# h1 split before its transpose, staged and transposed by DMA; four stage slots, an early bias, two banks for transposed scores

**Trace summary.** The page is one execution under the profiler, slowest core; times in us unless marked ns, Lnnn a source line. Parts: engine busy times, 40 slices in busy tenths (PEclk is TensorE's granted clock), DMA queues, the critical chain, the costliest instruction groups (busy, mean ns, idle before and its releaser), DMA issues.

```text
span 1858.7 us, 23633 instructions
## 1 busy us (share of the span) xinstructions
PE 1816.0 (98%) x8710; PEld 867.5 (47%) x8710; DVE 981.0 (53%) x2067; ACT 657.5 (35%) x1062; POOL 67.6 (4%) x80
## 2 busy tenths in 40 slices
PE   6999979999999999999999999999899999999999
PEld 3444534444444444444444444444444444444444
DVE  7766465565556556667676887766761212200000
ACT  3322454444444445544554545554530000000000
POOL 0000000000000000000000000000000000000000
PEclk9999989999999999999999999999999999999999
DMA  5102176666677777887889999999989966744300
GB/s 180 48 32 74 63 178 172 158 181 179 171 175 183 197 182 180 192 215 191 222 206 222 233 233 260 253 253 255 251 196 241 268 188 169 201 107 115 105 17 23
DMA packets 531896, 323.85 MB, mean 174 GB/s; under 512 B 411216, under 2 KB 468560, under 8 KB 521552
## 3 DMA queue, kind: packets, MB, share of 16 engines
q1 hardware_dynamic: 531792, 322.51, 67.8%
HBM read 142.08 MB, written 79.69 MB: 119 GB/s over the span
## 4 chain that ended last, share of the span: by engine, by line
PE 84%; DVE 5%; DMA 4%; ACT 3%; issue 3%; SPq 0%; POOL 0%; DVEq 0%; ACTq 0%; POOLq 0%
PE banks L1060 29%; PE banks L1146 27%; PE banks L1192 24%; PE banks L1066 4%; DMA arena<-shared 2%; ACT probs L583 1%; DVE shared L722 1%; DMA x_sb<-in_x 1%; ACT shared L613 1%; DVE probs L873 1%; DVE probs L881 1%; DVE shared L855 0%; DVE stats L742 0%; ACT shared L577 0%; DMA scores_scratch<-scoresT_sb 0%
## 5 line engine op out<-in xcount | busy, mean ns | idle before, releaser
L1146 PE MATMUL banks<-s_hi,arena 128*128 128x512 f16 x2048 | 630.0, 380 | 0.0
L1146 PE MATMUL banks<-s_lo,arena 128*128 128x512 f16 x1024 | 388.7, 380 | 0.0
L1146 PEld LDWEIGHTS banks<-s_hi,arena 128*128 128x128 f16 x2048 | 200.6, 98 | 232.9 <-issue 1.5
L613 ACT ACTIVATE shared<-probs 128x512 f16<-128x512 f32 x237 | 147.2, 625 | 249.9 <-DMA arena<-shared 225.0
L722 DVE SCALAR_TENSOR_TENSOR shared<-probs,shared 128x512 f16<-128x512 f32 x237 | 165.8, 703 | 119.5 <-ACT shared L613 119.4
L1060 PE MATMUL banks<-gT_hi 128*128 128x512 f16 x576 | 219.1, 380 | 0.0
L1060 PE MATMUL banks<-gT_lo,gT_hi 128*128 128x512 f16 x576 | 219.1, 380 | 0.0
L1060 PE MATMUL banks<-gT_hi,gT_lo 128*128 128x512 f16 x576 | 219.1, 380 | 0.0
L1027 DVE TENSOR_TENSOR s_lo<-s_lo,probs 128x512 f32<-128x512 f32 x32 | 22.1, 692 | 366.1 <-ACT s_lo L691 366.1
L873 DVE CUSTOM_DVE_ANT_0 probs<-banks,shared 128x512 f32<-128x512 f32 x144 | 98.9, 691 | 195.0 <-PE banks L1060 192.6
L1192 PE MATMUL banks<-gT_hi,arena 128*128 128x512 f16 x512 | 194.0, 379 | 0.0
(11 more groups left out here) (95 smaller groups left out, 1648.8 us busy)
## 6 DMA issues: line engine op xcount, KB each, us to landing
arena<-in_adj SPq DMA_DIRECT2D x64, 1024.0 KB, 6.1
adj_scratch<-shared SPq DMA_DIRECT2D x128, 256.0 KB, 5.5
scores_scratch<-scoresT_sb SPq DMA_DIRECT2D x112, 256.0 KB, 2.3
probs<-scores_scratch SPq DMA_DIRECT2D x112, 256.0 KB, 3.7
s_lo<-in_adj SPq DMA_DIRECT2D x16, 1024.0 KB, 5.6
arena<-in_x SPq DMA_DIRECT2D x8, 1024.0 KB, 5.3
x_sb<-in_x SPq DMA_DIRECT2D x32, 256.0 KB, 3.9
x_scratch<-x_sb SPq DMA_DIRECT2D x32, 256.0 KB, 5.8
```

What stands on the lines that cost most here:

```text
L613: nc.scalar.activation(stage[slot][:, 0], probs[:, c * CW:(c + 1) * CW], ACT.Copy, scale=P_SCALE).then_inc(pT_hi_made, 1)
L1146: last = nc.tensor.matmul(att_ps[i % 2], pT[:, c, h, b, :], s[:, j, :], start=(j == 0 and m == 0), stop=(j == TILES - 1 and m == 2))
```

**Starting point.**

| | before |
|---|---|
| time, median of 3 (range) | 1861.09 us (1858.03 to 1862.14) |
| the profiled execution: time, span | 1860.47 us, 1858.7 us |
| PE, DVE, ACT, POOL busy | 98%, 53%, 35%, 4% |
| granted TensorE clock, mean | 0.996 |
| one VectorE add of two 128x512 f32 tiles (L1027) | 692 ns |
| load of an x group, 1 MB, issue to landing | 5.3 us |
| DMA transposes of staged probabilities in 1200 to 1300 us, issue to landing | 5.9 us |

**Reference program.**

```python
h = relu(layernorm(x))
node_att = softmax(h @ node_w, axis=0)
g = h @ edge_w
edge_att = softmax(where(adj > 0, g @ g.T, NEG_BIG), axis=1)
x1 = x + adj * (node_att * edge_att) @ (h @ weight) + bias
h1 = relu(layernorm(x1))
out = x1 + relu((adj @ h1) @ weight1)
```

**Modification.** h1 is made in SBUF as before. ScalarE and VectorE now split it from there into a stage slot, and a DMA transpose on the queue of SyncE brings it into h1T; TensorE's transpose of h1 is gone, and make_y stands most of a row step later. The two stage slots become four, shared by probabilities and h1 (one new tile takes the place of the bias tile; raw scores keep one slot instead of two). The bias is added to x by VectorE in the projection and the sum is stored in DRAM, from where the row steps load it; before, GpSimd added it in each row. Transposed scores alternate between two PSUM banks, one of them that of the transposed h1 before.

```diff
-STAGE, RAW, MOVED = 0, 2, 4
-SLOTS = [[STAGE, STAGE + 1]] * 5 + [[STAGE, STAGE + 1, RAW + 1], [STAGE, STAGE + 1, RAW + 1, MOVED + 1],
-         [STAGE, STAGE + 1, RAW + 1, MOVED + 1, RAW, MOVED]]
+RAW, MOVED = 4, 5
+SLOTS = [[0, 1, 2, 3]] * 6 + [[0, 1, 2, 3, MOVED + 1], [0, 1, 2, 3, MOVED + 1, RAW, MOVED]]
...
+H1_AFTER = 5
...
-        scoresT_ps = banks[:, 3, :]
+        scoresT_ps = [banks[:, b, :] for b in (3, 6)]
         att_ps = [banks[:, b, :] for b in (4, 5)]
-        h1T_ps = banks[:, 6, :]
...
@@ SyncE @@
+            def store_xb(g):
+                sp.wait_ge(xb_made, g * GT + GT)
+                sp.dma_start(xb_dram[g * GT:(g + 1) * GT].rearrange("t p d -> p t d"), xb).then_inc(xb_out, 16)
+
+            for g in range(GROUPS):
+                if g + 2 < GROUPS:
                     sp.wait_ge(h_made, g * GT + GT)
-                    sp.dma_start(xg[:, half_], x_groups[bass.ds(g + 2, 1)].rearrange("o p t d -> (o p) t d")
-                                 ).then_inc(xg_in[half_], 16)
+                store_xb(g)
+                if g + 2 < GROUPS:
+                    sp.dma_start(xg[:, g % 2], x_groups[g + 2]).then_inc(xg_in[g % 2], 16)
...
-                sp.dma_start(x_sb[:, :], x_tiles[i]).then_inc(x_in, 16)
+                sp.dma_start(x_sb[:, :], xb_dram[i]).then_inc(x_in, 16)
...
+            def transpose_h1(i):
+                sp.wait_ge(h1_lo_made, i + 1)
+                wait_from(sp, y_done, i)
+                sp.dma_start_transpose(h1T[:, :, :, :].rearrange("p h k n -> p (h k) n"),
+                                       stage[stages()[i, "h1"][0]].rearrange("p h n -> p (h n)")).then_inc(h1T_in, 16)
...
                     transpose_probs(i, c)
+                    if c == H1_AFTER and i >= 2:
+                        transpose_h1(i - 2)
...
             load_adjT(0, 1, 0, adjT_in_first[1])
+            transpose_h1(TILES - 2)
             next_x(TILES - 1)
             load_adjT(0, 2, 0, adjT_in_first[2])
             sp.wait_ge(att_done, TILES * CHUNKS - CHUNKS // 2)
             load_adjT(0, 3, 0, adjT_in_first[3])
+            transpose_h1(TILES - 1)
...
@@ GpSimd @@
-            def add_bias(i):
-                pool.wait_ge(x_in, i * 16 + 16)
-                nc.gpsimd.tensor_tensor(x_sb[:, :], x_sb[:, :], bias_sb[:, :], ALU.add).then_inc(xb_made, 1)
...
@@ ScalarE @@
-            def h1T_hi_of(i):
-                act.wait_ge(h1T_done, i + 1)
-                nc.scalar.activation(h1T[:, 0].rearrange("p k n -> p (k n)"), h1T_ps, ACT.Relu).then_inc(h1T_hi_made, 1)
+            def h1_hi_of(i):
+                act.wait_ge(h1_made, i + 1)
+                slot = stage_free(i, "h1")
+                nc.scalar.activation(stage[slot][:, 0], h1_sb[:, :], ACT.Relu).then_inc(h1_hi_made, 1)
...
@@ VectorE @@
+            def add_bias(g, slot, t):
+                if isinstance(g, int) and g == 0:
+                    dve.wait_ge(bias_in, 16)
+                else:
+                    dve.wait_ge(xb_out, g * 16)
+                nc.vector.tensor_tensor(xb[:, t], xg[:, slot, t], bias_sb[:, :], ALU.add).then_inc(xb_made, 1)
...
-            def h1T_lo_of(i):
-                dve.wait_ge(h1T_hi_made, i + 1)
-                nc.vector.scalar_tensor_tensor(out=h1T[:, 1].rearrange("p k n -> p (k n)"), in0=h1T_ps, scalar=0.0,
-                                               in1=h1T[:, 0].rearrange("p k n -> p (k n)"),
-                                               op0=ALU.max, op1=ALU.subtract).then_inc(h1T_lo_made, 1)
+            def h1_lo_of(i):
+                dve.wait_ge(h1_hi_made, i + 1)
+                to = stage[stages()[i, "h1"][0]]
+                nc.vector.scalar_tensor_tensor(out=to[:, 1], in0=h1_sb[:, :], scalar=0.0, in1=to[:, 0],
+                                               op0=ALU.max, op1=ALU.subtract).then_inc(h1_lo_made, 1)
...
@@ TensorE @@
-                wait_from(pe, scoresT_made, m)
-                transposed(scoresT_ps, lambda b: raw[:, raw_slot(m), b * P:(b + 1) * P], scoresT_done)
-
-            def transpose_h1(i):
-                pe.wait_ge(h1_made, i + 1)
-                wait_from(pe, h1T_lo_made, i)
-                transposed(h1T_ps, lambda k: h1_sb[:, k * P:(k + 1) * P], h1T_done)
+                wait_from(pe, scoresT_made, m - 1)
+                transposed(scoresT_ps[m % 2], lambda b: raw[:, b * P:(b + 1) * P], scoresT_done)
 
             def make_y(i):
-                pe.wait_ge(h1T_lo_made, i + 1)
+                pe.wait_ge(h1T_in, (i + 1) * 16)
...
-                    if c == 4 and i >= 2:
-                        transpose_h1(i - 2)
-                    if c == 6 and i >= 2:
-                        make_y(i - 2)
+                    if c == 1 and i >= 3:
+                        make_y(i - 3)
```

More of the change, by code:

```diff
@@ L75, in is_moved @@
     return c > i // SUPER
-def raw_slot(m):
-    return m % 2 if RAW + 1 not in SLOTS[moved_at(m) // SUPER] else 0
 def moved_slot(m):
@@ L88, in moved_at @@
     return next(i for i in range(TILES) if moved(i + 1, (i + 1) // SUPER + 1) > m)
-def raw_before(m):
-    return max([k + 1 for k in range(m) if raw_slot(k) == raw_slot(m)], default=0)
 def moved_before(m):
     return sum(moved_slot(k) == moved_slot(m) for k in range(m))
+H1_AFTER = 5
 @functools.lru_cache(None)
 def stages():
[L104 to L109, removed]
+    turns = []
+    for i in range(TILES):
+        for c in range(CHUNKS):
+            turns.append((i, c))
+            if c == H1_AFTER and i >= 2:
+                turns.append((i - 2, "h1"))
+    turns += [(TILES - 2, "h1"), (TILES - 1, "h1")]
+    used, holds, found = {}, {}, {}
+    for n, turn in enumerate(turns):
+        row = turn[0] if turn[1] != "h1" else min(turn[0] + 2, TILES - 1)
+        slots = SLOTS[row // SUPER]
+        slot = min(slots, key=lambda k: (used.get(k, -1), slots.index(k)))
+        found[turn] = (slot, holds.get(slot))
+        used[slot], holds[slot] = n, turn
     return found
@@ L135, in build_program @@
     scores_dram = nc.dram_tensor("scores_scratch", (TILES, P, N), f32, kind="Internal").ap()
+    xb_dram = nc.dram_tensor("xb_scratch", (TILES, P, D), f32, kind="Internal").ap()
     x1_dram = nc.dram_tensor("x1_scratch", (TILES, P, D), f32, kind="Internal").ap()
     x_groups = x.rearrange("(g t p) d -> g p t d", t=GT, p=P)
-    x_tiles = x.rearrange("(t p) d -> t p d", p=P)
     adj_tiles = adj.rearrange("(t p) n -> t p n", p=P)
@@ L162, in build_program @@
         h1T = sb("h1T", [P, 2, KD, P], f16)
-        bias_sb = sb("bias_sb", [P, D], f32)
+        more_stage = sb("more_stage", [P, 2 * CW], f16)
         ident = sb("ident", [P, P], f32)
@@ L191, in build_program @@
         node_w_sb = h1_sb
+        bias_sb = x_sb
+        xb = shared[:, 4096:8192].bitcast(f32).rearrange("p (t d) -> p t d", t=GT)
         node_products = h1T[:, :, :, :].rearrange("p h k n -> p (h k n)").bitcast(f32)
@@ L197, in build_program @@
         penalty = shared[:, 2048:4096].bitcast(bf16).rearrange("p (s n) -> p s n", s=2)
-        raw = shared[:, 6144:8192].bitcast(f32).rearrange("p (s n) -> p s n", s=2)
-        stage = ([shared[:, 4096 + 1024 * k:5120 + 1024 * k] for k in range(2)] + [raw[:, k].bitcast(f16) for k in range(2)]
+        raw = shared[:, 7168:8192].bitcast(f32)
+        stage = ([shared[:, 4096 + 1024 * k:5120 + 1024 * k] for k in range(3)] + [more_stage[:, :], raw.bitcast(f16)]
                  + [scoresT_sb[:, k].rearrange("p b n -> p (b n)").bitcast(f16) for k in range(2)])
@@ L274, in build_program @@
         xb_made = sem("xb_made")
+        xb_out = sem("xb_out")
         score_done = sem("score_done")
@@ L291, in build_program @@
         h1_made = sem("h1_made")
-        h1T_done = sem("h1T_done")
-        h1T_hi_made = sem("h1T_hi_made")
-        h1T_lo_made = sem("h1T_lo_made")
+        h1_hi_made = sem("h1_hi_made")
+        h1_lo_made = sem("h1_lo_made")
+        h1T_in = sem("h1T_in")
         y_done = sem("y_done")
@@ L338, in _ @@
             sp.dma_start(bias_sb[:, :], bias.rearrange("(o n) -> o n", o=1).to_broadcast((P, D))).then_inc(bias_in, 16)
-            with sp.Fori(0, (GROUPS - 2) // 2) as s:
-                for half_ in range(2):
-                    g = s * 2 + half_
+            def store_xb(g):
[3 more added lines that the diff above has]
+                if g + 2 < GROUPS:
                     sp.wait_ge(h_made, g * GT + GT)
-                    sp.dma_start(xg[:, half_], x_groups[bass.ds(g + 2, 1)].rearrange("o p t d -> (o p) t d")
-                                 ).then_inc(xg_in[half_], 16)
+                store_xb(g)
+                if g + 2 < GROUPS:
+                    sp.dma_start(xg[:, g % 2], x_groups[g + 2]).then_inc(xg_in[g % 2], 16)
             def load_adj(n):
@@ L357, in _ @@
             load_adj(1)
+            sp.wait_ge(xb_out, GROUPS * 16)
             load_x(0)
@@ L378, in transpose_probs @@
                 sp.dma_start_transpose(pT[:, c].rearrange("p h b n -> p (h b) n"),
```

(90 more changed lines are left out.)

**Effect.** Change in run time: +0.58%.

The changed kernel took 1873.05 us (median of 5 runs, 1867.93 to 1874.88) against 1861.1 us before: slower, ratio 1.0058 (95% interval 1.0048 to 1.0069). The profiled execution is the slowest of the five, with a span of 1873.1 us. The loss comes from two places, and between them lies a gain.

| | before, us | after, us | later by |
|---|---|---|---|
| first scores of row 0 on TensorE | 191.69 | 208.76 | 17.1 |
| row maximum of row 23 on VectorE | 1127.00 | 1131.23 | 4.2 |
| first matmul of adj @ y on TensorE, the rows done | 1408.90 | 1423.76 | 14.9 |

The account below looks back on a forecast made before the run. The prediction took TensorE as the bound, busy 97.76 of 100 us mid-row. Gains of about 32 us less 10 us of added costs gave about 22 us, so 1839 us, with 1826 to 1856 holding it 8 times in 10.

Parts of the forecast that it names:

- the early bias: Projection: 32 bias adds of 0.69 us on VectorE, third x group's load behind the first sum's store; costs 5 us.
- the transposes taken off TensorE: Rows: 128 fp32 transposes of h1 leave TensorE's stream, 19.4 us busy, counted in full as gain.
- The wait for h1: Rows: TensorE's 6.5 us waiting for h1 and 2.2 us for its split should go, make_y coming later.
- One transpose more per row: Rows: one more DMA transpose beside eight, where the DMA share reads 1.06 and 1.01; 3 us allowed.
- My case for the slower side: DMA queues full from 1200 to 1360 us, 6 us a row, bigger projection stall: near 1870 us; slower 0.11.
- the two banks for transposed scores: Rows: perhaps 4 of 7.7 us waited for the copy go; the 5.0 us waited for raw stay.
- The tail: End: last h1 transposed behind four transposed loads of adj, just before make_y needs it; costs 2 us.

**Why the prediction was wrong.**

I forecast 1839 us (1826 to 1856); it took 1873.05, slower than before where I said faster. Three terms failed: the early bias cost 17.1 us of the projection where I put 5, the transposes taken off TensorE were worth some 14 us where I put 19.4, and the late rows, where I counted on waits going away, lost 10.6 us.

**The main cause of the loss is the early bias, and in it the load of the third x group.** I had seen it and priced it at 5 us of TensorE time, for all of the adds and the stall together. It cost 17.1 us: the first scores stood at 208.76 us instead of 191.69. 13.3 of them are one stall: the load may not overwrite its slot before the first group's bias is added, goes out at 37.42 us instead of 13.34, VectorE waits 8.71 us for it, TensorE 10.49, and the next 12 matmuls take 5.16 us instead of 2.75 at the lower clock. With the first group's bias left out and its load early again, the kernel took 1861.63 us, 11.4 less; with no bias at all 1857.41, 15.6 less. The step that failed is the size of this term: I saw that the load goes behind the store, but not how long VectorE's next instruction would stand for it, nor the clock after it. The other adds cost 3.7 us over the next five groups, since they stand in VectorE's order ahead of the splits of the support (TensorE's wait for those splits: 1.2 us before, 4.5 after, and 1.2 again with no bias at all).

**The gain from the transposes was counted by their busy time.** I counted 19.4 us for 128 transposes, 0.61 us for four. But their ends overlap with the next matmuls. Four transposes of the same shape in the projection of the kernel before, and the product behind them:

```profile
32.20 0.60 PE L1066 MATMUL banks<-ident,arena 128*128 128x128 f32 x4
32.64 2.75 PE L1060 MATMUL banks<-arena,probs 128*128 128x512 f16 x12
```

From start to start they hold TensorE's stream for 0.44 us, and just this is what each steady row gained (44.5 to 44.1 us, 35.4 to 35.0 us): over 32 tiles some 14 us, an estimate from these rows. The Trainium skill ("TensorE: Matmul & The Clock Gate", Part 4: PE-mode transpose) gives about 275 ns for one 128x128 transpose, measured with bf16, in a kernel. The trace agrees with 274 ns for fp32, but that is the length of one from start to end, and no price of several in a row.

**The wait for h1 did not go: it changed its owner.** I took the 6.5 us for h1 and the 2.2 us for its split off, because make_y stands later. In the changed kernel TensorE waits 9.8 us for the landing of h1, all of it in the late rows; one such wait of 4.50 us was followed by 12 matmuls at 5.30 us instead of 2.76. make_y was put after the second block of products, but its operand is transposed behind the sixth chunk of the row that these products belong to. While TensorE lags most of a row behind, that is early enough; in the last rows it is not. With make_y two blocks later, and nothing else moved, the kernel took 1865.31 us, 7.7 less, and TensorE ran at full clock from 1300 to 1360 us instead of 0.94 of it.

**One transpose more per row: the price was not in the DMA engines.** I allowed 3 us for fuller DMA engines, and named them as the strongest way to a slower kernel. The loss in the late rows is there (252.5 us from the row maximum of row 23 to that of row 31, before 238.6), but it is mainly one of order. SyncE issues in order; the transpose of h1 stood there for 1.7 to 3.6 us in each late row ahead of score loads that the next row's maximum waits for. The Trainium skill ("DMA: Bandwidth & Descriptors", Anatomy of one DMA — SWDGE (gpsimd) path) says that semaphore waits are taken by the issuing sequencer and that the DMA engines only consume their queues; the trace, where SyncE issues, agrees as far as it goes: a transpose of h1 issued at 1277.28 us took SyncE 3.60 us, and the next issue began at 1280.94. VectorE's waits for score loads grew from 17.2 to 47.1 us while one load landed in 3.6 us as against 3.8. Moving that one issue to the end of the row took 1871.2 us, no clear gain: the wait for raw scores in the late rows fell from 6.9 to 1.0 us, but make_y then waited 13.9 us. Moving both that issue and make_y, on top of the kernel whose first group has no bias, gave 1845.63 us, 16.0 less than that kernel's 1861.63, with every transpose still there and a DMA share of 1.06. There the late rows took 236.2 us. How the 16 us divide between queue and place of make_y has no single answer: on the changed kernel the queue alone brought 1.85 us, within the spread, and the place alone 7.7, and they hide each other. TensorE still waited 7.8 us for h1 in the late rows of the kernel with both. My case for the slower side, near 1870 us, was thus half right: it had a bigger stall in the projection, and full DMA engines at 6 us a row, which the runs do not bear out.

**Near in size by luck:** the two banks for transposed scores. I expected 4 of the 7.7 us waited for their copy, and no change in the 5.0 us waited for raw scores. The wait for the copy went to nothing, and that for raw scores, which now have one slot, rose to 9.7 us before 1100 us of the span. The sum fell from 12.7 to 9.7 us, 3 us: two misses that nearly cancel. **The tail:** I allowed 2 us for the last h1 behind four loads of adj. It cost nothing, and the end came 0.4 us nearer: 19.0 us from the first matmul of adj @ y to the one behind the last make_y, 19.4 before. What the two banks, the four stage slots, and GpSimd's bias add leaving the chain of x1 were worth was not tried one by one.

**What to carry to other kernels.**

When work is moved into an earlier stage, look for the buffer that it keeps longer: the load that waits to overwrite it may be the one that the stage needs next. Work that moves from an engine to a DMA queue also takes a place in that queue's order; put it behind the issues that the critical chain waits for, and its consumer late enough for it, and change both together, since one of them alone may show next to nothing. Price matmuls taken from a full TensorE by the distance between starts, not by busy time.

**What the runs showed of the hardware that I had not expected.**

One stop of 10.49 us in the projection was followed by 12 matmuls at 5.16 us instead of 2.75, and waits of 4.71 and 4.80 us before make_y, with the transpose of h1 last in the row's queue order, by 5.28 and 5.30 us for its 12 instead of 2.76: such a stop cost another 2.4 to 2.5 us in clock. Shorter stops went either way. In the changed kernel a wait of 3.32 us before make_y was followed by 4.42 us for its 12, but one of 3.63 us for raw scores by four transposes at full clock (0.66 us, against 1.12 behind a wait of 5.02 us). A wait of 2.22 us at 1314.81 us, with the transpose last in the queue order, was followed by 2.76 us, full clock.

Issuing a DMA transpose of staged probabilities or of h1 in the late rows, from 1120 to 1400 us, took SyncE 1.23 us at the least and up to 4.37 us over all the kernels tried, while a plain 256 KB score load took 0.32 us to issue at the least, nearly always under 1 us, and 1.53 at most. What makes one issue longer than another is not shown. A longer issue is paid by all that stands behind it in the queue.
